# Three bias rows of a four-layer graph network: two of them loaded repeated to every partition, and all queues reordered

**Profile.** The page is one execution under the profiler, slowest core; times in us unless marked ns, Lnnn a source line. Parts: engine busy times, 40 slices in busy tenths (PEclk is TensorE's granted clock), DMA queues, the critical chain, the costliest instruction groups (busy, mean ns, idle before and its releaser), DMA issues.

```text
span 292.0 us, 7307 instructions; the slowest of 8 cores (290.2 to 292.0 us)
## 1 busy us (share of the span) xinstructions
PE 285.8 (98%) x2442; PEld 266.4 (91%) x2442; DVE 254.2 (87%) x968; ACT 198.7 (68%) x638; POOL 74.7 (26%) x114
## 2 busy tenths in 40 slices
PE   8998999999999999999999999999999999999996
PEld 3787899999999999999999999999999899989895
DVE  2699999999999998989999889889989769648994
ACT  1388774879689757965686778676874895228571
POOL 2000112303339030207213410224123223160001
PEclk9999999999999999999999999999999999999999
DMA  6992462002003000100010000100010001010002
GB/s 132 271 299 58 128 90 53 4 0 56 0 4 70 22 1 3 37 2 18 3 38 19 2 1 2 54 2 2 2 36 2 1 3 36 2 36 3 2 1 72
DMA packets 14910, 11.48 MB, mean 39 GB/s; under 512 B 2965, under 2 KB 13978, under 8 KB 14874
## 3 DMA queue, kind: packets, MB, share of 16 engines
q1 hardware_dynamic: 14874, 11.03, 14.4%
HBM read 8.93 MB, written 2.10 MB: 38 GB/s over the span
## 4 chain that ended last, share of the span: by engine, by line
PE 84%; DMA 4%; SPq 4%; DVE 3%; ACT 3%; issue 1%; ACTq 0%
PE ps L1609 76%; PE ps L1922 5%; DMA adj_ji<-adj_t 4%; PE ps L1623 2%; ACT area_a L681 2%; SPq L268 2%; PE ps L1751 1%; SPq L290 1%; SPq L286 1%; PE ps L1770 1%; DVE stats L968 0%; DVE product L1082 0%; PE ps L1729 0%; DVE wout_lo L1015 0%; DVE ps L1176 0%
## 5 line engine op out<-in xcount | busy, mean ns | idle before, releaser
L372 POOL TENSOR_TENSOR rstd<-veps,expo 128x2 f32<-128x2 f32 x32 | 23.2, 725 | 123.8 <-DVE veps L976 123.7
L681 ACT ACTIVATE area_a<-ps,row_max 128x128 f32<-128x128 f32 x128 | 45.3, 399 | 6.1 <-DVE row_max L1176 6.0
L1176 DVE CUSTOM_DVE_ANT_0 ps<-penalty,ps 128x128 f32<-128x128 f32 x128 | 32.8, 321 | 2.0 <-PE ps L1609 1.9
L681 ACT ACTIVATION_READ_ACCUMULATOR area_a<-ps,row_max 128x1 f32 x128 | 30.7, 240 | 0.0
L414 POOL TENSOR_TENSOR x_biased<-x,bias_rows 128x256 f32<-128x256 f32 x16 | 11.8, 756 | 66.9 <-DVE x L1207 62.4
L968 DVE BATCH_NORM_STATS2 stats<-x 128x6 f32<-128x256 f32 x64 | 23.8, 413 | 5.4 <-DMA x<-x 5.4
L1609 PE MATMUL ps<-k_lo,h_hi 128*128 128x256 f32 (+1 forms) x96 | 26.3, 286 | 0.1
L1609 PE MATMUL ps<-k_hi,h_hi 128*128 128x256 f32 (+1 forms) x96 | 25.7, 280 | 0.0
L1609 PE MATMUL ps<-k_hi,h_lo 128*128 128x256 f32 (+1 forms) x96 | 24.6, 296 | 0.0
L1186 DVE TENSOR_TENSOR area_a<-area_a,inv_exps 128x512 f32<-128x512 f32 x32 | 22.3, 711 | 0.2
L1193 DVE TENSOR_TENSOR area_b<-ps,bias_T 128x512 f32<-128x512 f32 x32 | 21.2, 683 | 1.0 <-PE ps L1922 1.0
(11 more groups left out here) (175 smaller groups left out, 963.4 us busy)
## 6 DMA issues: line engine op xcount, KB each, us to landing
x<-x SPq DMA_DIRECT2D x8, 256.0 KB, 3.5
out_x<-x SPq DMA_DIRECT2D x7, 256.0 KB, 2.1
area_a<-l_wqkv SPq DMA_DIRECT2D x3, 512.0 KB, 8.0
adj_ij<-adj SPq DMA_DIRECT2D x8, 128.0 KB, 4.0
adj_ji<-adj_t SPq DMA_DIRECT2D x8, 128.0 KB, 3.6
area_b<-l_wk SPq DMA_DIRECT2D x3, 256.0 KB, 7.3
area_c<-l_w SPq DMA_DIRECT2D x2, 256.0 KB, 9.0
area_c<-l_wout SPq DMA_DIRECT2D x1, 512.0 KB, 12.7
```

Of the source, the lines that this page charges most:

```text
L372: gp.tensor_tensor(rstd[k][n % 2][:, :], veps[k][n % 2][:, :], expo[:, :], ALU.pow).then_inc(sem[f"rstd{k}"], 1)
L681: e = act.activation(half(exps, q)[:, i, :], bank(f"dots{q}", n)[:, i * N:(i + 1) * N], ACT.Exp, bias=half(row_max, q)[:, i:i + 1], scale= ...
L1176: last = dve.tensor_tensor_reduce(out=scores, in0=penalty[n % 2][:, q // 2, :], in1=scores, scale=1.0, scalar=CAP, op0=ALU.add, op1=ALU.mi ...
```

**Old kernel.**

- time, median of 3 runs: 295.33 us (293.67 to 297.35)
- the profiled execution: 294.0 us, its slowest core's span 292.0 us
- spans of the 8 cores: 290.2 to 292.0 us, granted clock 1.00 on all
- TensorE matmul busy: 285.8 us (98%)
- TensorE weight load busy: 266.4 us (91%)
- VectorE busy: 254.2 us (87%)
- ScalarE busy: 198.7 us (68%)
- GpSimd busy: 74.7 us (26%)
- chain that ended last: TensorE 84%, DMA 4%, SyncE's issues 4%, VectorE 3%, ScalarE 3%

**Reference program.**

```python
h = relu(layernorm(x)); x = x + L0(h, adj)   # 3 hops: sum_k (T^k h) Wk[k] + bk[k], relu; T = normalised adj * exp(leaky(..))
h = relu(layernorm(x)); x = x + L1(h, adj)   # softmax attention over adj > 0.5, elu
h = relu(layernorm(x)); x = x + L2(h, adj)   # GCN: adj @ (h W1) + b1, relu; ... W2, b2, relu; ... W3, + b3
h = relu(layernorm(x)); x = x + L3(h, adj)   # 8 heads of attention plus exp(-adj) and mask terms, @ W_out + b_out
# x: (128 graphs, 128 nodes, 256), adj: (128, 128, 128), float32
```

**Change tried.**

`b3` and `b_out` are now loaded by two DMAs that repeat the row to all 128 partitions (128 KB each in SBUF), behind a semaphore of their own. One product for `bk` is left, and VectorE copies 256 columns instead of 768. Of the single idle matmuls behind the first twelve, two are left of four. The queues of SyncE, TensorE, ScalarE, VectorE and GpSimd have a new order over nearly their whole length, and the PSUM banks of nearly all tiles are dealt out anew. No other operation is changed. The core of the diff, with the opening of the queues:

```diff
-                sp.dma_start(b3_row, l2_b3.rearrange("(a n) -> a n", a=1)).then_inc(sem["b_in"], 16)
-                sp.dma_start(bout_row, l3_bout.rearrange("(a n) -> a n", a=1)).then_inc(sem["b_in"], 16)
+
+            def load_row_biases():
+                sp.dma_start(b3_bc, l2_b3.rearrange("(a n) -> a n", a=1).broadcast_to([P, D])).then_inc(sem["row_biases"], 16)
+                sp.dma_start(bout_bc, l3_bout.rearrange("(a n) -> a n", a=1).broadcast_to([P, D])).then_inc(sem["row_biases"], 16)
...
             load_x(2)
             load_weight("k2")
             load_bias_rows()
+            load_weight("k1")
             load_weight("k0")
-            load_weight("k1")
+            load_adj(1)
             load_x(3)
-            load_adj(1)
             load_weight("wq")
+            load_weight("wv")
+            load_adj_t(1)
+            load_weight("g1")
             load_weight("w1")
-            load_weight("wv")
+            load_weight("wout")
+            load_row_biases()
             load_adj(2)
-            load_weight("g1")
-            load_weight("wout")
-            load_adj_t(1)
-            load_weight("g3")
-            load_adj(3)
-            load_weight("g2")
-            load_x(4)
-            load_adj(4)
             load_weight("wk")
             load_adj_t(2)
+            load_x(4)
             load_adj_t(3)
+            load_weight("g2")
+            load_adj(3)
+            load_adj(4)
+            load_weight("g3")
...
# x2_bias, GpSimd
-                gp.wait_ge(*upto("bias_rows", 1))
+                gp.wait_ge(sem["row_biases"], 32)
...
# VectorE
-                dve.tensor_copy(bias_rows[:, 0:2, :], bank_of("bias", 1, 0)).then_inc(sem["bias_rows"], 1)
-                dve.tensor_copy(bias_rows[:, 2, :], bank_of("bias", 1, 1)[:, 0:D]).then_inc(sem["bias_rows"], 1)
+                dve.tensor_copy(bsum, bank("bias", 1)[:, 0:D]).then_inc(sem["bias_rows"], 1)
...
-            attention_bias()
             attention0_lo()
             low_part("k2", D)
             f_apply0(2)
+            attention_bias()
             low_part("k0", D)
             low_part("k1", D)
+            f_stats0(3)
             biases()
-            f_stats0(3)
             f_transition(1)
+            f_apply0(3)
             f_h0_lo(2)
-            f_apply0(3)
             low_part("wq", INNER)
-            low_part("w1", D)
             low_part("wv", INNER)
             f_h0_lo(3)
+            low_part("w1", D)
             f_hops(1)
+            f_cap(1)
             f_x1(1)
-            f_cap(1)
             f_stats1(1)
             f_transition(2)
...
# TensorE
-                pe.wait_ge(sem["b_in"], 48)
-                mm(bank_of("bias", 1, 0)[:, 0:D], ones[:, :], bk_rows[:, :])
-                mm(bank_of("bias", 1, 0)[:, D:2 * D], ones[0:1, :], b3_row)
-                mm(bank_of("bias", 1, 1)[:, 0:D], ones[0:1, :], bout_row).then_inc(sem["bias_rows"], 1)
+                pe.wait_ge(sem["b_in"], 16)
+                mm(bank("bias", 1)[:, 0:D], ones[:, :], bk_rows[:, :]).then_inc(sem["bias_rows"], 1)
...
             keep_clock(1, WARM_UP)
+            f_transpose0(1)
             keep_clock(2, 1)
-            attention_constant()
             keep_clock(3, 1)
-            keep_clock(4, 1)
-            keep_clock(5, 1)
-            f_transpose0(1)
             attention0()
             attention1()
-            biases(h0_lo=1)
+            attention_constant(h0_lo=1)
             f_hop2_hi(1)
             f_hop2_lo(1)
-            f_transpose0(2)
+            f_transpose0(2, c0=1)
+            biases(att1_rows=1)
             f_logits0(1)
-            f_hop1(1, bias_rows=1)
-            f_hop0(1)
+            f_hop1(1)
+            f_hop0(1, bias_rows=1)
             f_trans_T(1)
-            f_hop2_hi(2)
+            f_transpose0(3)
             f_agg1(1)
-            f_transpose0(3)
+            f_hop2_hi(2, h0_lo=2)
             f_hop2_lo(2)
             f_agg0(1)
             f_logits0(2)
-            f_hop1(2)
-            f_hop0(2, h0_lo=3)
-            f_hop2_hi(3, x1=1)
+            f_hop0(2)
+            f_hop1(2, h0_lo=3)
+            f_hop1(3, x1=1)
             f_trans_T(2)
-            f_hop1(3, att1_rows=1)
+            f_hop2_hi(3)
+            f_hop2_lo(3)
             f_agg1(2)
```

More of the change, by code:

```diff
@@ L153, in build @@
             "attc": (0,),
[L154 to L161, removed]
[3 rows of a table removed]
[L165 to L171, removed]
[16 rows of a table removed]
-            "warm": (0, 0, 1, 1, 1),
+            "att0": (1,),
+            "T_h0": (0, 0, 4, 0, 1, 4, 6, 6),
+            "SUP2": ((1, 3), (0, 1), (3, 5), (1, 6), (4, 3), (2, 6), (6, 4), (1, 6)),
+            "bias": (2,),
+            "COL_LOGITS0": (1, 0, 3, 6, 3, 2, 1, 7),
+            "AGG1": (3, 4, 2, 2, 7, 4, 1, 4),
+            "att1": (2,),
+            "TRANS_T": (1, 0, 0, 6, 3, 5, 5, 7),
[3 rows of a table added]
+            "H_PRIME": (7, 6, 6, 5, 0, 3, 4, 2),
+            "ZT": (5, 3, 3, 6, 3, 0, 0, 3),
+            "Y1": (6, 0, 3, 0, 4, 4, 1, 3),
+            "SUP_A": (2, 2, 7, 5, 0, 2, 3, 5),
+            "Y2": (2, 2, 5, 3, 2, 2, 5, 2),
+            "SUP_B": (5, 7, 3, 3, 5, 2, 2, 7),
+            "OUT": (7, 0, 5, 3, 1, 0, 7, 7),
[16 rows of a table added]
+            "warm": (0, 1, 1),
         }
@@ L440, in _ @@
             power(0, 6)
+            distance(1)
+            x2_bias(2)
+            masks(1)
             power(2, 2)
@@ L443, in _ @@
             power(1, 4)
-            x2_bias(2)
             power(2, 3)
-            masks(1)
+            power(0, 7)
             bias(1)
+            masks(2)
             x3_bias(1)
             distance(2)
+            power(3, 2)
+            bias(2)
+            power(1, 5)
             x2_bias(3)
-            masks(2)
-            power(0, 7)
             masks(3)
-            power(3, 2)
-            power(1, 5)
             power(2, 4)
-            bias(2)
+            distance(3)
             x2_bias(4)
-            power(1, 6)
+            bias(3)
+            power(0, 8)
+            distance(4)
             x3_bias(2)
             power(3, 3)
+            power(1, 6)
+            x2_bias(5)
             power(2, 5)
-            distance(3)
-            x2_bias(5)
+            power(1, 7)
             masks(4)
-            power(0, 8)
-            bias(3)
+            bias(4)
             x3_bias(3)
             power(3, 4)
-            distance(4)
-            power(1, 7)
-            bias(4)
+            x2_bias(6)
+            power(2, 6)
             masks(5)
+            x3_bias(4)
             distance(5)
-            power(2, 6)
-            x3_bias(4)
             power(3, 5)
             power(1, 8)
-            x2_bias(6)
+            bias(5)
+            masks(6)
+            distance(6)
+            x2_bias(7)
+            bias(6)
             power(2, 7)
-            masks(6)
-            bias(5)
-            x2_bias(7)
             x3_bias(5)
             power(3, 6)
+            masks(7)
+            x2_bias(8)
+            distance(7)
             power(2, 8)
[L487 to L490, removed]
+            x3_bias(6)
             bias(7)
-            x3_bias(6)
-            x2_bias(8)
+            masks(8)
             power(3, 7)
@@ L743, in _ @@
             f_z1(2)
-            f_agg1(4)
             f_exp0(5)
@@ L771, in _ @@
             f_apply1(4)
+            s_sup_a(2)
             s_q(1)
-            s_sup_a(2)
+            relu_hi(2, 2)
             s_k_01(1)
-            relu_hi(2, 2)
+            f_agg1(6)
+            relu(2, 2)
             f_logits1(4)
-            relu(2, 2)
             f_apply2(3)
-            f_agg1(6)
-            f_zt(3)
-            f_adj_hi(2)
             f_exp1(4)
             s_sup_b(2)
+            f_zt(3)
             f_exp_adj(2)
+            s_exps(0, 1)
             s_exps(3, 1)
-            s_exps(1, 1)
[L787 to L791, removed]
+            relu_hi(1, 3)
+            f_h0(7)
+            f_z1(4)
+            f_adj_hi(3)
+            relu(1, 3)
+            s_exps(1, 1)
             s_v(1)
@@ L811, in _ @@
[L811 to L817, removed]
+            s_ot(1, 1)
+            s_exps(1, 2)
+            s_ot(0, 1)
+            f_zt(4)
+            s_exps(0, 2)
+            f_apply1(5)
+            s_exps(2, 2)
+            relu_hi(1, 4)
+            relu(1, 4)
+            f_logits1(5)
+            f_exp_adj(4)
+            s_exps(3, 2)
+            s_sup_b(3)
+            s_sup_a(4)
@@ L818, in _ @@
+            f_exp0(7)
+            f_exp1(5)
+            relu_hi(2, 4)
+            relu(2, 4)
+            s_v(2)
+            f_trans_T(7)
             f_z1(5)
[L819 to L822, removed]
+            f_apply1(6)
+            f_agg1(7)
+            f_adj_hi(4)
             s_h3(3)
             f_neg(5)
-            f_trans_T(7)
-            f_apply1(6)
-            f_adj_hi(4)
+            f_logits1(6)
+            s_sup_b(4)
@@ L828, in _ @@
```

(483 more changed lines are left out.)

488 lines of the change are left out of this document (183 added, 305 removed), and 38 rows, old and new, of the table BANK.

**Estimate beforehand.** The prediction took TensorE to bound the kernel. Gains of 0.2 + 0.3 + 0.8 = 1.3 us, plus 0.2 us for later queues, made 1.5 us, taking 295.33 us to a stated 293.7 us, range 291.2 to 296.6 us.

**Outcome.** The kernel now needs 0.7% more time.

The changed kernel takes 296.59 us (median of 20 runs, 295.09 to 298.13) against 294.30 us for the kernel before, measured beside it (20 runs). The ratio is 1.007, 95% interval 1.0055 to 1.0085: slower by 0.7%, where a gain was forecast, and 2.9 us above the 293.7 us forecast. The single execution that was profiled took 296.27 us. Now and then an execution of any kernel runs in a slower state, with a lower granted clock on whole dies (one of the kernel before, 330.92 us), and such executions are left out of every ratio here.

A forecast was written before the change was run, and what follows sets the result against it.

The forecast's parts named there:

- TensorE bounds the kernel: Whole kernel: TensorE is busy 285.8 of 292.0 us, so any gain comes from the first 30 us.
- The products that go and the idle matmuls: Start of TensorE's queue: most of the b3 and b_out products' 1.02 us becomes a wait; idle matmuls give nothing.
- 0.2 us from the earlier low part: VectorE, low part of k2: the attention constant is no longer computed ahead of it, giving some 0.2 us.
- 0.3 us from the bias product in a gap: TensorE, behind the second transposes: the bk product fits the 0.32 us wait for sup2's copy, giving up to 0.3 us.
- 0.8 us from the wait ahead of pair 2's transition: TensorE before pair 2's transpose: of a 1.00 us wait, 0.8 us goes, as VectorE arrives sooner and TensorE has other work.
- The repeated rows add 256 KB to a load queue: Load queue, full up to 20 us: adj of pair 2 comes later, but is used only at about 26 us.
- Slower would come by ten small gaps in TensorE's queue: Slower case: new order opens TensorE gaps, some ten VectorE waits of 0.3 to 0.5 us, near 298 us; over 2% slower: 0.04.
- the 1.5 us of the sum: Total forecast gain: 0.2 + 0.3 + 0.8 = 1.3 us, and 0.2 us for the later queues.

The follow-up runs named there:

- the mended kernels: The changed kernel with the repeated row loads issued after g3 (0.9972), reading different rows (0.9959), or issued behind adj of pair 2 (0.9966); ratios to the kernel before.
- the kernels with the loads put right: The changed kernel with its two row loads issued after g3 (0.9972), reading different rows (0.9959), or issued behind adj of pair 2 (0.9966); ratios to the kernel before.

**Why the prediction was wrong.**

The forecast was 293.7 us, a gain of some 1.5 us on the 295.33 us that the kernel before had in its first three executions. Measured side by side, the kernel before took 294.30 us and the changed one 296.59 us, a loss of 2.3 us.

The main cause: the two DMAs that read one 1 KB row for all 128 partitions are much slower on some cores than ordinary loads of the same size, and adj of pair 2 stood right behind them. With these two loads in place the kernel took 1.007 of the time before; with the same two loads reading 128 different rows each, 0.9959 (0.9940 to 0.9978); with adj of pair 2 issued one place ahead of them, 0.9966 (0.9952 to 0.9979). Between 20 and 22 us of the slowest core the repeated rows moved at 78 GB/s with the DMA engines 0.93 busy, the different rows at 327 GB/s.

Point by point:

- "TensorE bounds the kernel, the gain has to come from the first 30 us and the middle passes it on." Borne out for the loss: the middle stayed full (39.91 of 40.00 us), and the loss was made before 35 us. Where exactly the small gain of the mended kernels was made, no run separates.
- "The products that go and the idle matmuls give nothing by themselves." Consistent with the trace: TensorE still waited 0.69 us there, on the slowest core, for the low part of the first weight.
- "0.2 us from the earlier low part, 0.3 us from the bias product in a gap." Neither size held. As the slowest core of each run is another core, the medians over the eight cores of the profiled executions are compared. The first weight's products began at 11.45 us instead of 12.06 us, 0.6 us sooner. The bias product, 0.69 us long, filled more than the gap of 0.32 us and cost some 0.35 us instead of giving 0.3. Together 0.25 us were left at the next transposes (14.28 for 14.53 us), half of what was forecast.
- "0.8 us from the wait ahead of pair 2's transition, as VectorE copies 256 columns less and no longer waits for adj_t." The copies shrank by 512 columns, not 256; their 0.68 us was read rightly. The 1.00 us of wait was that of one core: the eight cores of the kernel before waited 0.30 to 1.00 us there, in the median 0.61 us. On the five cores of the changed kernel that were not held up by adj the wait was gone, as reasoned, but on three it grew to between 2.3 and 3.1 us. In the kernels with the loads put right no core had that wait, and the medians of this transpose were 26.3 to 26.4 us, against 26.5 us before: other work stands ahead of it in the new queues, and little was won by then.
- "The repeated rows add 256 KB to a load queue that is full up to 20 us, and adj of pair 2 comes later, but it is used only at about 26 us." This is the step that failed. It put nothing into the sum for the two row loads: it judged them by their bytes, and took the 6 us between 20 and 26 us for slack enough. They landed at 22.9 and 25.7 us on the slowest core, and adj at 27.7 us, 2.8 us after VectorE had come for it.
- "Slower would come by ten small gaps in TensorE's queue, near 298 us." The way was wrong: on three cores there was one gap, in a stretch that the forecast had looked at. With that gap removed the changed kernel gained 0.3 to 0.4%, some 0.8 to 1.2 us, which is less than the 1.5 us of the sum. (From 295.33 us the sum of 1.5 us gives 293.8 us, not 293.7.) That 296.59 us lies inside the stated 291.2 to 296.6 us is luck.

The gap cost more than its length. In the same execution core 7 did pair 2's transpose 2.86 us later than core 2 (29.32 and 26.46 us). At the next wait of TensorE, for pair 2's `agg`, it was 4.51 us behind (34.39 and 29.88 us), at pair 3's transpose 4.28 us (40.66 and 36.38 us), and it ended 4.2 us later (294.4 and 290.2 us). So some 1.6 us more were lost in the 5 us behind the gap. In the window from 30 to 34 us the granted clock was 0.58 on core 7 and 1.00 on core 2; from 30 to 32 us it was 0.50, the lower of two levels. There such matmuls started 0.21 us apart, before the gap 0.12 us. The Trainium skill, "TensorE: Matmul & The Clock Gate", section "Part 1: The HAM clock gate", gives 1.2 and 2.4 GHz as the two states of the clock gate, and says that the gate follows how busy TensorE has been. The 0.50 behind the gap agrees.

Not all of the loss is that gap. Core 0 was at 293.2 us with a full clock: it had waited for weight `w1`, which was issued ahead of the row loads and landed at 23.6 us. With different rows no core of any execution was above 291.8 us, and with adj of pair 2 first none was above 291.5 us. The first says that this loss too goes with the repeated rows, but by which way is not shown.

Left open: what in the memory makes the same row slow, and why some cores are late and others not. All eight cores issue these loads within 4 us of each other, each from its own copy. The late ones are spread over neighbours (0 and 1, 2 and 3, and so on): of 80 such pairs in 20 executions one core was over 292.4 us in 60 and both in 2, where some 13 with both would be expected if the 64 late spans fell by chance. This points to something that two neighbours share, but it is an inference; loads that the cores do not make together were not tried. The kernel with different rows also reads another tensor than the bias; that part was not varied by itself.

**What to carry to other kernels.**

A DMA that repeats one short row of HBM to all partitions must not be priced by its bytes: here it could keep the DMA engines busy at a quarter of the usual rate, and what was issued behind it waited. Put it behind every load with a near deadline, or leave the spread to an engine that has time; look for a stretch where the DMA share is high and the GB/s are low. On a metric of the slowest core read the waits of every core, before the change and after: a load that was in time on five cores and up to 3.2 us late on three was, for the metric, a late load, and a wait of 1.00 us on the slowest core was 0.61 us in the median. Do not read a gain off the slowest cores of two runs, as they are two different cores.

**What the runs showed of the hardware that was not expected.**

- Two loads of 128 KB that each read one 1 KB row 128 times brought the DMA rate of the cores that suffered most down to 36 to 97 GB/s at a busy share of 0.7 or more, in whichever place they were issued (slow at 16, at 20 or at 30 us). In the same execution other cores kept 140 to 238 GB/s between 20 and 22 us. With different rows all eight moved 234 to 343 GB/s there. The Trainium skill, "DMA: Bandwidth & Descriptors", section "Latency and other measured facts", reports lower rates for copies whose partitions step through HBM by a large power of two, and infers that the streams meet in the same channels. Whether a step of zero is a case of that, no run here shows.
- A TensorE gap of 2.7 us, once on a core, in a stretch otherwise full, was followed by a granted clock of 0.58 over the window from 30 to 34 us and cost 4.2 us in all. A gap of 1.7 us on another core of the same execution left its clock at 1.000.
- A gap of 4.7 us in the kernel before with only the row loads changed was followed by granted clocks of 0.64 and 0.51 over two windows of 4 us.
